# A context load of 123 rows issued as two DMAs, of 112 and of 11 rows

**Trace summary.** How to read it: one execution, slowest core, us unless ns; L and a number is a source line. 1 busy time by engine, 2 the same in 40 slices (tenths; PEclk the granted TensorE clock), 3 DMA queues, 4 the chain that set the end, 5 groups by cost and what they waited for, 6 DMA issues and landing times. The chain is left out here.

```text
span 2324.5 us, 58430 instructions
## 1 busy us (share of the span) xinstructions
PE 2142.2 (92%) x22343; PEld 1578.5 (68%) x22343; DVE 1757.7 (76%) x3664; ACT 1847.1 (79%) x3141; POOL 1945.1 (84%) x1175
## 2 busy tenths in 40 slices
PE   7899999999989899999999899999998899989998
PEld 4677676767766666676766666667676676667765
DVE  5777778787877877778777887777877778776765
ACT  5888887888886788887888778888887788778872
POOL 3798888989887888888988788888898888888992
PEclk9999999999999999999999999999999999999999
DMA  2110000000000000000000000000000000000000
GB/s 71 39 36 12 2 2 12 2 13 1 13 1 2 12 2 12 2 11 12 2 12 2 2 12 2 12 2 21 2 2 12 2 12 2 1 2 9 4 2 10
DMA packets 16980, 22.23 MB, mean 10 GB/s; under 512 B 5232, under 2 KB 14592, under 8 KB 16704
## 3 DMA queue, kind: packets, MB, share of 16 engines
q1 hardware_dynamic: 15600, 18.30, 2.5%
q10 hardware_dynamic: 1104, 0.20, 0.1%
HBM read 16.27 MB, written 2.10 MB: 8 GB/s over the span
## 5 line engine op out<-in xcount | busy, mean ns | idle before, releaser
L1429 POOL TENSOR_TENSOR EL<-PF,EH 124x1024 f16<-124x1024 f32 x828 | 1763.0, 2150 | 245.1 <-PE PS L536 83.1
L831 ACT ACTIVATE PF<-PS 124x512 f32<-124x512 f32 x1664 | 977.2, 601 | 252.1 <-PE PS L518 246.1
L534 PE MATMUL PS<-Ch,EH 123*128 123x97 f16 (+1 forms) x6656 | 767.1, 207 | 74.0 <-POOL EL L1429 59.2
L534 PEld LDWEIGHTS PS<-Ch,EH 123*128 123x128 f16 (+1 forms) x6656 | 608.8, 98 | 241.2 <-issue 124.6
L996 DVE TENSOR_SCALAR_CACHE_REDUCE EH<-PF 124x1024 f16<-124x1024 f32 x621 | 747.0, 1209 | 24.4 <-ACT PF L831 24.3
L536 PE MATMUL PS<-Cl,EL 123*128 123x97 f16 (+1 forms) x6656 | 763.7, 207 | 0.0
L1019 DVE CUSTOM_DVE_ANT_1 over<-over,PS 128x806 f32<-128x806 f32 x512 | 506.8, 990 | 272.5 <-ACT over L853 136.2
L536 PEld LDWEIGHTS PS<-Cl,EL 123*128 123x128 f16 (+1 forms) x6656 | 598.0, 98 | 168.5 <-issue 1.7
L517 PE MATMUL PS<-AH,ChT 97*124 97x512 f16 x1664 | 646.1, 388 | 26.3 <-ACT PF L831 24.7
L518 PE MATMUL PS<-AL,ClT 96*124 96x512 f16 x1664 | 633.7, 381 | 0.0
L853 ACT ACTIVATE over<-PS 128x806 f32<-128x806 f32 x512 | 431.6, 843 | 40.0 <-PE PS L557 18.9
(11 more groups left out here) (222 smaller groups left out, 1816.3 us busy)
## 6 DMA issues: line engine op xcount, KB each, us to landing
Cf<-in_ctx SPq DMA_DIRECT2D x16, 599.6 KB
X<-in_x SPq DMA_DIRECT2D x16, 128.0 KB, 2.4
out_x<-X SPq DMA_DIRECT2D x16, 128.0 KB, 1.7
msk<-in_attention_mask SPq DMA_DIRECT2D x4, 256.0 KB, 4.4
AH<-mh SPq DMA_DIRECT2D x63, 2.0 KB
xWqT<-in_xWqT SPq DMA_DIRECT2D x2, 256.0 KB, 7.4
xWo<-in_xWo SPq DMA_DIRECT2D x2, 256.0 KB, 4.0
fw<-in_fw SPq DMA_DIRECT2D x2, 256.0 KB, 3.3
```

What stands on the lines that cost most here:

```text
L534: pe.matmul(PS[:, 6, u0:u0 + DC + 1], EH[0:kr, r, qs], Ch[j][0:kr, t, :], start=(t == 0 and q == 0), stop=False, skip_group_check=True)
L831: act.activation(PF[:, n % PRING, :], PS[0:KP, 4 + n % 2, :], ACT.Exp).then_inc(sg("ex"), 1)
L1429: pool.tensor_tensor(EL[:, r - 1:r + 1, :], PF[:, f - 1:f + 1, :], EH[:, r - 1:r + 1, :], ALU.subtract).then_inc(sg("lo_pool"), 1)
```

**Timings so far.**

| | before |
|---|---|
| time, median of 3 runs | 2325.37 us |
| time of the profiled execution | 2325.73 us |
| span of the profile | 2324.5 us |
| TensorE matmul, busy | 2142.2 us (92%) |
| GpSimd, busy | 1945.1 us (84%) |
| ScalarE, busy | 1847.1 us (79%) |
| VectorE, busy | 1757.7 us (76%) |
| DMA, all queues | 22.23 MB, mean 10 GB/s |
| context load of 123 rows | 16 DMAs of 599.6 KB |

**Computes.**

```python
def _L0_xattn_ref(x, context, Wq, Wk, Wv, Wo, bo):      # x (16, 256, 128), context (16, 1601, 96)
    q = (x @ Wq).reshape(B, Nq, HEADS, DIM_HEAD).transpose(0, 2, 1, 3)
    k = (context @ Wk).reshape(B, Nc, HEADS, DIM_HEAD).transpose(0, 2, 1, 3)
    v = (context @ Wv).reshape(B, Nc, HEADS, DIM_HEAD).transpose(0, 2, 1, 3)
    sim = jnp.einsum('bhid,bhjd->bhij', q, k) * SCALE
    attn = jax.nn.softmax(sim, axis=-1)
    out = jnp.einsum('bhij,bhjd->bhid', attn, v)
    return out.transpose(0, 2, 1, 3).reshape(B, Nq, HEADS * DIM_HEAD) @ Wo + bo

x = x + _L0_attn_ref(_layernorm(x), ...)
x = x + _L0_xattn_ref(_layernorm(x), ctx_768, ...)
x = x + _L0_ffn_ref(_layernorm(x), ...)                 # on 31 chosen tokens of a batch
```

**Modification.** The DMA of 123 partitions becomes two, of partitions 0 to 111 and 112 to 122, with the same bytes from the same addresses; the two small ones for partition 123 stay. A batch's load so adds 64 instead of 48 to its semaphore, and the step that reads the tile first waits for that.

```diff
+EVEN_ROWS = KP // 16 * 16            # KP = 124, so 112
...
-                    w.wait_ge(sg("in_ctx"), 48 * (b + 1))
+                    w.wait_ge(sg("in_ctx"), 64 * (b + 1))
...
-                sp.dma_start(Cf[0:KP - 1, :, :],
-                             c[b, 0:upto, :].rearrange("(p t) d -> p t d", t=KT)).then_inc(sg("in_ctx"), 16)
+                whole = c[b, 0:upto, :].rearrange("(p t) d -> p t d", t=KT)
+                for ps in (slice(0, EVEN_ROWS), slice(EVEN_ROWS, KP - 1)):
+                    sp.dma_start(Cf[ps, :, :], whole[ps, :, :]).then_inc(sg("in_ctx"), 16)
```

**After the run.** New time over old: 0.9974, so close to no change.

| | before | changed |
|---|---|---|
| time, median of 8 runs | 2327.23 us (2325.31 to 2328.21) | 2320.91 us (2319.50 to 2323.54) |
| time of the profiled execution | 2325.73 us | 2320.88 us |
| span of the profile | 2324.5 us | 2319.6 us |

The ratio is 0.9974 with a 95% interval of 0.9965 to 0.9983: 6.3 us faster, by the medians. The kernel before took 2327.23 us in these 8 runs, 1.9 us more than in the 3 runs that the forecast started from; the forecast gain was 7.3 us. On 2327.23 us the interval is a gain of 4.0 to 8.1 us, so the times alone cannot tell a gain of 6.3 us from one of 7.3; what follows is read from the profiles.

What follows compares the result with a forecast made beforehand. Kernel bound by its in-order engines, but by a transfer where the change acts: 2325.4 less 6.8 us of wait and 0.5 us of clock is 2318.1 us, range 2315.3 to 2321.0 us.

Steps and rivals of the forecast that it cites:

- the sum: Whole kernel: the 6.8 us wait goes, all behind the maximum shifts as much, plus 0.5 us of clock: 2318.1 us.
- How many engines carry a DMA: Context load: 123 rows run on 3 of 16 engines; 112 rows expected on all 16, 600 KB in 2.5 us.
- The wait goes: Opening, batch 0: the load lands at 7 to 9 us, before VectorE asks at 9.73 us, removing 6.8 us idle.
- Everything behind it shifts by 6.8 us: Opening as a chain: everything behind the maximum of batch 0 starts earlier by the whole removed wait, 6.8 us.
- 0.5 us of clock regained: TensorE after the opening's wait: granted clock 0.50 there; with the wait gone, about 0.5 us is taken back.
- The high end of the range: Forecast range's upper limit, 2321.0 us: half of the shift lost to another wait in the opening.
- The rival that it ends slower: Score maxima's row transfers delayed on the same queue: TensorE waits some 1 us in 15 batches, about 2333 us; slower 0.02.

**Why the prediction was right in its cause and wrong in two terms of its sum.**

The main cause of the measured gain of 6.3 us: the context load of batch 0 ran on 3 of 16 DMA engines, VectorE stood idle for 6.8 us before it could take the maximum of the loaded context, and the end of the kernel hung on that; on 16 engines the load lands before VectorE asks. Shown by three runs: split for batch 0 alone the kernel took 0.9972 of the time before (the full change 0.9974), split for batches 1 to 15 alone 1.0000, and split into two DMAs of 111 and 12 rows 0.9993, with the wait back at 6.5 us. The step that failed is the sum: that everything behind the maximum shifts by the whole 6.8 us, and that 0.5 us of clock comes on top. In the first profile of the changed kernel the shift was 5.8 us, the clock first gave 0.8 us back and then took 2.2 us, and 4.4 us reached the main loop.

Four profiles have a wide first load, one on 16 engines: two of the changed kernel, one with only the load of batch 0 split, and one of the changed kernel with idle-time matmuls added on TensorE.

- **How many engines carry a DMA.** The forecast read 3 of 16 from a DMA share of 0.19 at 80 GB/s and took the rows' divisors for the reason. That held: 112 + 11 rows gave a share of 0.85 at 252 GB/s, 111 + 12 rows 0.19 at 80 GB/s, and 59 rows, a prime, a share of 0.06 at 25 GB/s, which is one engine. The Trainium skill, DMA: Bandwidth & Descriptors, section "Why a DMA increments its semaphore by 16 and not by 1", states this rule: as many engines as the largest number up to 16 that divides the slowest dimension on both sides. By that rule 123 and 111 rows have 3, 112 and 64 have 16 and 59 have 1. The shares measured for 123, 111, 112 and 59 rows agree; the 64 rows went in a burst that raised a stretch of 2 us to 0.49, above 3/16.
- **The wait goes.** Right: 6.8 us of idle time before the maximum, none after, in all four profiles with the wide first load. The 15 other loads were expected to matter nothing, and with them alone split nothing changed.
- **Everything behind it shifts by 6.8 us.** This term was too big. The maximum can start only when VectorE's earlier work is done, and the forecast took 9.73 us for that from the one trace before. In the four profiles with the wide first load that moment was 10.74 to 12.26 us, so the maximum moved by 4.3 to 5.8 us, not by 6.8. In two of them TensorE was still slow: an idle-time matmul of 512 columns took 0.63 us at 6.69 us, where the kernel before took 0.38 us at 6.48 us, and the products of the queries took 1.22 us in place of 0.70. In the other two TensorE was as fast as before at 6.5 us (0.38 us), then waited 2.06 us, by the profile for a bias load, and the granted clock at 10 to 14 us was 0.50 in one and 0.67 in the other. The wait for the context had hidden any such delay: by the one trace before, VectorE could have been ready 6.8 us later at no cost.
- **0.5 us of clock regained.** Right in one place, wrong as a sum. The fall of the clock to 0.50 behind the wait (0.59 on average at 14 to 22 us) did go, and the lead grew from 5.8 to 6.6 us. But in one profile the clock fell at 28 to 36 us instead (0.59), and the lead was 4.4 us at the main loop; in two it fell at 10 to 14 us (0.50 and 0.67), with 4.5 and 5.3 us left. With only the load of batch 0 split it was recorded as 1.00 in both places, and 6.6 us stayed. In the four profiles the main loop began 4.4, 4.5, 5.3 and 6.6 us earlier than before: the forecast of 7.3 us had no row for what a shorter opening can lose.
- **The time.** 2320.91 us is 2.8 us above the forecast and lies at the upper edge of its range. Of this, 1.9 us is the kernel before, which took 2327.23 us beside it and not the 2325.37 us that the forecast started from, and 1.0 us is gain: 6.3 us against 7.3. As a ratio the forecast is 0.9969, inside the measured 0.9965 to 0.9983, so the two terms above are wrong by the profiles and not by the times. Nor do the profiles add up to the median gain: they show 4.4 to 6.6 us at the start of the main loop, and the profiled execution of the kernel before was itself 1.5 us faster than its median, for which no trace has the reason. The high end of the range was meant for half of the shift lost to another wait, which is 3.4 us and would be 2321.5 us, not the 2321.0 us given; two of the profiles show such a wait, of 2.06 us.
- **The rival that it ends slower**, because wide loads delay the small row transfers of the score maxima, did not show: it had been priced at 15 us, and with the 15 later loads alone split the time was 1.0000 of before (0.9992 to 1.0009).

What stays open: whether VectorE is ready later because of the wide load. The 2.06 us wait for the bias was there in two of the four profiles with a wide first load, was 0.9 us in one with 123 rows and 1.5 us with 64 + 59 rows, and was absent in the other four. The bias (0.5 KB) took 4.2, 4.2 and 5.0 us to land beside a first load of 123 or 111 + 12 rows, 5.6 us beside 64 + 59, and 3.4, 4.6, 6.1 and 6.1 us beside the wide one: the ranges overlap. The products that wait do not read this bias; the kernel counts both weights and both biases on one semaphore and waits for all four, and no run has them apart. That TensorE was still slow after 6 us stood in two of the four wide profiles and in none of the others, which is too few to lay it to the load.

Also open is what decides where the clock falls. The same opening had the fall at 28 to 36 us once and not another time; filling TensorE's pauses there gave a ratio of 0.9963, but with an interval that overlaps that of the change. The Trainium skill, TensorE: Matmul & The Clock Gate, section "What you observe", says that the moment at which matmuls turn fast at the start varies from run to run. The two profiles of the changed kernel agree: an idle-time matmul of 512 columns took 0.38 us at 4.90 us in one, and still 0.63 us at 6.69 us in the other.

**What to carry to other kernels.**

When one DMA is slower than its bytes explain, compare the DMA share of a stretch in which it runs alone with k/16, for k engines, and look at the divisors of its number of rows: here 123 rows ran at 80 GB/s, 112 + 11 rows at 252 GB/s, and with 64 + 59 rows the kernel was slower than with no split at all (1.0031 of before). Repair only the transfer that something waits for; 15 faster loads that were hidden were worth nothing. When such a wait goes, count the gain up to the next engine that becomes ready, from more than one profile, since a wait hides the scatter of everything beside it.

**What the runs showed of the hardware that was not expected.**

- Behind a narrow load, one on few engines, the issue of the next ones is held: SyncE needed 6.53 us to issue one weight load behind the 123 rows, 5.66 us behind 111 + 12, 6.27 and 5.85 us for two of them behind 64 + 59, and 0.61 us behind 112 + 11.
- In five profiles the granted clock is recorded as 1.00 at 6 to 14 us, yet in two of them (the changed kernel and the one with only the first load split) the pair of 128x256 f32 matmuls of the queries took 1.22 us, and in the other three (before, 111 + 12 rows, only the later loads split) 0.67 to 0.70 us. A recorded 1.00 in the first 10 us cannot be taken at its word; the matmuls' durations tell.
- In the main loop of all eight profiles the clock falls near the same three times, each time late in or right behind a wait of TensorE of 3.95 to 3.97 us for a product on VectorE (`VX`). These waits come from the kernel's own list of steps, and not from the opening. The first of these waits in the kernel before:

```profile
724.23 0.86 PE L567 MATMUL PS<-X2T,G 128*96 128x256 bf16 x6 [3.95 <-DVE VX L1294]
```

The stretches around them, from the kernel before, and then from the one with only the first load split, the mildest of the eight:

```profile
700.00:750.00 50.00, 44.53 (x463) 33.16 (x462) 38.84 (x72) 34.08 (x59) 37.28 (x25) 0.97 0.01 1
1250.00:1300.00 50.00, 44.91 (x463) 33.49 (x461) 35.62 (x73) 34.61 (x62) 38.32 (x26) 0.93 0.01 2
1850.00:1900.00 50.00, 43.29 (x429) 32.51 (x426) 40.01 (x71) 36.22 (x66) 37.21 (x21) 0.93 0.01 2
```

```profile
700.00:750.00 50.00, 44.18 (x446) 32.77 (x441) 39.88 (x73) 35.02 (x62) 37.81 (x25) 0.97 0.01 2
1250.00:1300.00 50.00, 43.25 (x450) 32.26 (x449) 38.94 (x77) 34.58 (x61) 36.07 (x26) 0.97 0.01 2
1850.00:1900.00 50.00, 47.04 (x471) 34.88 (x472) 39.12 (x73) 40.16 (x73) 39.02 (x22) 0.97 0.03 9
```

The wait is the same, but the fall behind it is deeper in one execution than in another. Two stretches at 0.97 instead of 0.93 go with a main loop that was 1.4 us shorter (2273.4 against 2274.8 us), which does not show that the clock is the whole of it. A change of 0.3% is measured beside a scatter of this size, and needs many runs.
